# Linear attention block: one-pass normalisation on GpSimd, k weights in halves, out projections five batches behind, Silu for the last two batches

### Which function is being tuned?

```python
xn = layer_norm(x, norm_g, norm_b)
q, k, v = ((xn @ W + b).reshape(B, T, 16, 16) for W, b in ((Wq, bq), (Wk, bk), (Wv, bv)))
q = softmax(q, axis=-1)              # over the 16 features of a head
k = softmax(k, axis=1)               # over the tokens
ctx = einsum('bnhd,bnhl->bhdl', k, v)
y = einsum('bnhd,bhdl->bnhl', q, ctx).reshape(B, T, D)
scale, shift = split(silu(cond) @ emb_W + emb_b, 2)
h = layer_norm(y, sn_g, sn_b) * (1 + scale) + shift
return x + cond * (silu(h) @ out_W + out_b)
```

### Which lines change?

The normalised x and y become one GpSimd operation per tile, (x - mean) * rstd, with no product and offset on VectorE before it; the 1 that the offset held is added in the high and low copies of the transposed x. Weight k is made high and low in two halves of rows, and the first projection of k begins with the high products. Out projections are five batches behind, and those of batches 2 to 7 stand after the last step in five banks. Batches 6 and 7 use the Silu function, with its table loaded after the high copy of batch 5. The statistics of x are taken one batch a step. The load of weight q comes before x of batch 1, and x of batches 2 to 7 waits for weight k to land. coef and bk_part move to GpSimd, as does the low part of weight q.

```diff
-                nc.scalar.activation(xt_hi[:, b % 2, :, :], ps_x[:, :, :], ACT.Identity).then_inc(xt_hi_done, 1)
+                nc.scalar.activation(xt_hi[:, b % 2, :, :], ps_x[:, :, :], ACT.Identity,
+                                     bias=1.0).then_inc(xt_hi_done, 1)
...
+            def normalise_y(b):
+                pool.wait_ge(rstd2_done, b + 1)
+                if b >= 1:
+                    pool.wait_ge(yt_mm, b)
                 for t in range(T):
+                    ins = nc.gpsimd.tensor_scalar(yhat[:, t, :], y[:, t, :], mv2[:, t, 0:1], rstd2[:, t:t + 1],
+                                                  ALU.subtract, ALU.mult)
+                ins.then_inc(yhat_done, 1)
...
+        out_bank = {b: ps_v for b in range(L - LAG + 1)}
+        out_bank.update({L - 4: ps_k, L - 3: halves(ps_t), L - 2: ps_q, L - 1: ps_v})
...
+            for b in range(1, L):
                 project_k(b)
                 transpose_q(b - 1)
-                if b >= 3:
+                if b < LAG:
+                    project_v(b)
+                else:
                     pe.wait_ge(v_done, b)
-                    project_out(b - 3, ps_v)
+                    project_out(b - LAG)
                 if b >= 2:
                     transpose_y(b - 2)
-                if b < L:
-                    transpose_x(b + 1)
-                attend_both(b - 1)
-                project_v(b)
+                transpose_x(b + 1)
+                attend(b - 1)
+                if b >= LAG:
+                    project_v(b)
                 transpose_ek(b)
                 project_q(b)
                 context(b)
 
+            project_k(L)
+            transpose_q(L - 1)
+            transpose_y(L - 2)
+            project_q(L)
+            project_v(L)
+            transpose_ek(L)
+            attend(L - 1)
             transpose_q(L)
+            context(L)
+            pe.wait_ge(v_done, B)
+            project_out(L - 5)
+            attend(L)
+            pe.wait_ge(ek_done, 2 * B)
+            project_out(L - 4)
             transpose_y(L - 1)
+            pe.wait_ge(ek_tok_done, B)
+            project_out(L - 3)
+            pe.wait_ge(q_sh_done, B)
+            project_out(L - 2)
+            pe.wait_ge(s_f_done, 2)
+            pe.wait_ge(y_done, L + 2)
+            transpose_y_last()
+            pe.wait_ge(o_g_done, L - 4)
+            project_out(L - 1)
             pe.wait_ge(eq_done, B)
...
+            project_out_last(0)
+            project_out_last(1)
...
+            nc.scalar.preload_act_table(ACT.Silu)
             act.wait_ge(yt_mm, L)
...
+            for h in range(C):
+                ins = silu_h(s_hi[:, L - 1, h, :], ps_s[:, h, :], 0, h)
+            ins.then_inc(s_hi_done, 1)
+            for h in range(C):
+                silu_h(s_f[:, 0, h, :], ps_s[:, h, :], 0, h).then_inc(s_f_done, 1)
+            for t in range(T):
+                toks = slice(t * P, (t + 1) * P)
+                act.wait_ge(yt_mm, L + t + 1)
+                for h in range(C):
+                    silu_h(s_f[:, 1, h, toks], yt_last[t][:, h, toks], 1, h).then_inc(s_f_done, 1)
```

More of the change, by code:

```diff
@@ L182, in _, with halves @@
             sp.wait_ge(stored, 16 * (L + T))
+        def halves(bank):
+            return bank.rearrange("p a n -> p (a n)").rearrange("p (a n) -> p a n", a=2)
+        out_bank = {b: ps_v for b in range(L - LAG + 1)}
+        out_bank.update({L - 4: ps_k, L - 3: halves(ps_t), L - 2: ps_q, L - 1: ps_v})
+        yt_last = (ps_s, ps_y[:, 1, :].rearrange("p (c n) -> p c n", c=C))
+        out_last = (ps_x[:, 0, :], ps_y[:, 0, 0:D])
         @block.tensor
@@ L211, in row @@
                     ins = mm(dst, coef[:, c:c + 1].to_broadcast([P, P]), w_raw[n][:, c, :],
-                             start=(c == 0), stop=False)
+                             start=(first and c == 0), stop=(c == C - 1))
                 return ins
@@ L227, in row_qv, with project_k0_hi, project_k0_lo @@
                 pe.wait_ge(inv_done, 1)
-                row(n, dst)
-                mm(dst, inv_row[:, :], bqv_row[:, k, :], start=False, stop=True).then_inc(u_mm[n], 1)
+                mm(dst, inv_row[:, :], bqv_row[:, k, :], start=True, stop=False)
+                row(n, dst, False).then_inc(u_mm[n], 1)
+            def project_k0_hi():
+                pe.wait_ge(xt_hi_done, 1)
+                for c in range(C):
+                    pe.wait_ge(w_hi_done["k"], c + 1)
+                    for h in range(C):
+                        mm(ps_k[:, h, :], w_hi["k"][:, c, h * P:(h + 1) * P], xt_hi[:, 0, c, :],
+                           start=(c == 0 and h == 0), stop=False, skip_group_check=True)
+                pe.wait_ge(xt_lo_done, 1)
+                for c in range(C):
+                    for h in range(C):
+                        mm(ps_k[:, h, :], w_hi["k"][:, c, h * P:(h + 1) * P], xt_lo[:, 0, c, :],
+                           start=False, stop=False, skip_group_check=True)
+            def project_k0_lo():
+                for c in range(C):
+                    pe.wait_ge(w_lo_done["k"], c + 1)
+                    for h in range(C):
+                        ins = mm(ps_k[:, h, :], w_lo["k"][:, c, h * P:(h + 1) * P], xt_hi[:, 0, c, :],
+                                 start=False, stop=(c == C - 1), skip_group_check=True)
+                ins.then_inc(k_mm, 1)
             def project_k(b):
@@ L248, in project_k, with project_tok @@
                 ins.then_inc(k_mm, 1)
-            def project_tok(dst, hi, lo, n, t):
+            def project_tok(dst, hi, lo, n):
                 for c in range(C):
-                    mm(dst[:, t, :], hi(c), w_hi[n][:, c, :], start=(c == 0), stop=False)
-                    mm(dst[:, t, :], hi(c), w_lo[n][:, c, :], start=False, stop=False)
+                    mm(dst, hi(c), w_hi[n][:, c, :], start=(c == 0), stop=False)
                 for c in range(C):
-                    ins = mm(dst[:, t, :], lo(c), w_hi[n][:, c, :], start=False, stop=(c == C - 1))
+                    mm(dst, lo(c), w_hi[n][:, c, :], start=False, stop=False)
+                for c in range(C):
+                    ins = mm(dst, hi(c), w_lo[n][:, c, :], start=False, stop=(c == C - 1))
                 return ins
@@ L321, in context, with attend @@
                 ins.then_inc(ctx_mm, 1)
[L323 to L329, removed]
+            def attend(b):
                 pe.wait_ge(eq_done, b + 1)
@@ L333, in attend_both @@
                     pe.wait_ge(den_done, 2)
-                attend(b, 0)
-                ins = attend(b, 1)
-                ins.then_inc(y_mm, 1)
+                for t in range(T):
+                    for h in range(C):
+                        ins = mm(ps_y[:, t, h * HC * W:(h + 1) * HC * W], eq[:, h, t * P:(t + 1) * P],
+                                 ctx_bd[:, h, :, :], start=True, stop=True)
+                    if t == T - 1 or b == L:
+                        ins.then_inc(y_mm, 1)
             def transpose_y(b):
-                pe.wait_ge(yhat_done, 2 * (b + 1))
+                pe.wait_ge(yhat_done, b + 1)
                 if b == 0:
@@ L357, in project_out, with transpose_y_last, project_out_last @@
                     toks = slice(t * P, (t + 1) * P)
-                    ins = project_tok(dst, lambda c: s_hi[:, b % 2, c, toks],
-                                      lambda c: s_lo[:, b % 2, c, toks], "o", t)
+                    ins = project_tok(out_bank[b][:, t, :], lambda c: s_hi[:, b, c, toks],
+                                      lambda c: s_lo[:, b, c, toks], "o")
                 ins.then_inc(o_mm, 1)
[L362 to L368, removed]
+            def transpose_y_last():
+                for t, done in enumerate((yhat_done, yhat1_done)):
+                    pe.wait_ge(done, B if t == 0 else 1)
+                    for h in range(C):
+                        ins = nc.tensor.transpose(yt_last[t][:, h, t * P:(t + 1) * P],
+                                                  yhat_l[:, t, h * P:(h + 1) * P], ident[:, :])
+                    ins.then_inc(yt_mm, 1)
+            def project_out_last(t):
                 pe.wait_ge(s_lo_done, L + t + 1)
                 toks = slice(t * P, (t + 1) * P)
-                project_tok(dst, lambda c: s_hi[:, L % 2, c, toks],
-                            lambda c: s_lo[:, L % 2, c, toks], "o", t).then_inc(o_mm, 1)
+                project_tok(out_last[t], lambda c: s_hi[:, L, c, toks],
+                            lambda c: s_lo[:, L, c, toks], "o").then_inc(o_mm, 1)
             pe.wait_ge(ones_done, 1)
@@ L394, in _ @@
             ins.then_inc(emb_mm, 1)
+            project_v(0)
+            project_q(0)
+            transpose_x(1)
+            transpose_ek(0)
             context(0)
-            for b in range(1, B):
+            for b in range(1, L):
                 project_k(b)
                 transpose_q(b - 1)
-                if b >= 3:
+                if b < LAG:
+                    project_v(b)
+                else:
```

(224 more changed lines are left out.)

268 lines of the change are left out of this document (91 added, 177 removed).

### What did one profiled run look like?

How to read it: one execution, slowest core, us unless ns; L and a number is a source line. 1 busy time by engine, 2 the same in 40 slices (tenths; PEclk the granted TensorE clock), 3 DMA queues, 4 the chain that set the end, 5 groups by cost and what they waited for, 6 DMA issues and landing times.

```text
span 108.3 us, 2055 instructions
## 1 busy us (share of the span) xinstructions
PE 91.7 (85%) x698; PEld 85.4 (79%) x698; DVE 79.0 (73%) x217; ACT 58.8 (54%) x129; POOL 46.2 (43%) x64
## 2 busy tenths in 40 slices
PE   6997889979968999999999999999999949154560
PEld 6975689969958998998999899899989929052540
DVE  0529999599883997689499768958886895840851
ACT  3206465063149765965796577569659657306400
POOL 6122413700799670854349074612724450240040
PEclk9999999999999999999999999999999999995555
DMA  2999970000000000110020002002000200002005
GB/s 72 307 314 368 416 319 8 0 3 0 0 0 6 0 0 3 66 37 0 0 97 3 0 6 97 0 0 98 2 6 0 97 0 0 0 0 97 0 0 194
DMA packets 4187, 7.08 MB, mean 65 GB/s; under 512 B 465, under 2 KB 1873, under 8 KB 4050
## 3 DMA queue, kind: packets, MB, share of 16 engines
q1 hardware_dynamic: 4032, 6.95, 17.8%
q10 hardware_dynamic: 146, 0.02, 0.1%
HBM read 4.87 MB, written 2.10 MB: 64 GB/s over the span
## 4 chain that ended last, share of the span: by engine, by line
PE 36%; issue 22%; DVE 17%; POOL 15%; DMA 5%; POOLq 1%; SPq 1%; ACT 1%; DVEq 0%
DMA x_all<-in_x 5%; PE ps_v L253 4%; POOL x_all L887 4%; PE ps_y L319 3%; POOL rstd L863 3%; PE ps_v L256 3%; PE ps_v L254 3%; PE ps_y L325 3%; DVE st L441 3%; POOL xhat L869 3%; PE ps_x L304 2%; POOL x_all L881 2%; PE ps_x L203 2%; PE ps_k L243 2%; PE ps_q L253 2%
## 5 line engine op out<-in xcount | busy, mean ns | idle before, releaser
L887 POOL TENSOR_TENSOR x_all<-o_g,x_all 128x512 f32<-128x512 f32 x7 | 9.0, 1279 | 24.2 <-DVE o_g L563 24.2
L863 POOL TENSOR_TENSOR rstd<-ve,minus_half 128x2 f32<-128x2 f32 x8 | 5.7, 708 | 15.2 <-DVE ve L540 15.2
L855 POOL TENSOR_TENSOR rstd<-ve,minus_half 128x2 f32<-128x2 f32 (+2 forms) x4 | 4.1, 1018 | 15.5 <-DVE ve L450 15.5
L881 POOL TENSOR_TENSOR x_all<-x_all,gob 128x512 f32<-128x512 f32 x8 | 10.3, 1289 | 0.6
L769 ACT ACTIVATE yhat<-y,nmr,rstd 128x256 f32<-128x256 f32 x14 | 7.7, 594 | 4.8 <-DVE nmr L544 4.8
L762 ACT ACTIVATE eq<-ps_x 128x512 f32<-128x512 f32 x8 | 4.8, 597 | 10.0 <-PE ps_x L304 10.0
L441 DVE BATCH_NORM_STATS2 st<-x_all 128x6 f32<-128x256 f32 x16 | 5.7, 413 | 5.9 <-DMA x_all<-in_x 5.9
L243 PE MATMUL ps_k<-xt_hi,wk_hi 128*128 128x256 f32 x32 | 8.9, 301 | 0.5 <-DVE xt_lo L466 0.5
L466 DVE TENSOR_TENSOR xt_lo<-ps_x,xt_hi 128x512 fp32r<-128x512 f32 x8 | 5.5, 688 | 5.2 <-ACT xt_hi L731 5.2
L869 POOL TENSOR_SCALAR xhat<-x_all,rstd,nmr 128x256 f32<-128x256 f32 x14 | 8.2, 595 | 2.2 <-DVE nmr L459 2.2
L253 PE MATMUL ps_v<-wv_hi,xt_hi 128*128 128x256 f32 x32 | 9.0, 302 | 0.0
(11 more groups left out here) (141 smaller groups left out, 288.6 us busy)
## 6 DMA issues: line engine op xcount, KB each, us to landing
out<-x_all SPq DMA_DIRECT2D x7, 256.0 KB, 2.0
x_all<-in_x SPq DMA_DIRECT2D x1, 1024.0 KB, 9.2
gate_bc<-in_cond SPq DMA_DIRECT2D x1, 1024.0 KB, 10.0
x_all<-in_x SPq DMA_DIRECT2D x2, 256.0 KB, 3.9
emb_sb<-in_emb_W SPq DMA_DIRECT2D x1, 512.0 KB, 6.1
x_all<-in_x SPq DMA_DIRECT2D x1, 512.0 KB, 7.0
wk_raw<-in_Wk SPq DMA_DIRECT2D x1, 256.0 KB, 3.1
wv_raw<-in_Wv SPq DMA_DIRECT2D x1, 256.0 KB, 4.9
```

Source lines behind the costliest of these rows:

```text
L863: nc.gpsimd.tensor_tensor(rstd2[:, :], ve2[:, :], minus_half[:, 0:T], ALU.pow).then_inc(rstd2_done, 1)
L881: nc.gpsimd.tensor_tensor(x_all[:, b, :, :], x_all[:, b, :, :], gob[:, :].unsqueeze(1).to_broadcast([P, T, D]), ALU.add).then_inc(xres_don ...
L887: nc.gpsimd.tensor_tensor(x_all[:, b, :, :], o_g[:, b % 2, :, :], x_all[:, b, :, :], ALU.add).then_inc(res_done, 1)
```

### How long did it take before?

| what | value |
|---|---|
| median of 3 runs | 110.8 us (110.48 to 110.92) |
| profiled execution, its own time | 110.2 us, span 108.3 us |
| TensorE matmul busy | 91.7 us (85%) |
| VectorE busy | 79.0 us (73%) |
| ScalarE busy | 58.8 us (54%) |
| GpSimd busy | 46.2 us (43%) |
| statistics of x, one tile (L441) | 413 ns, 16 of them |
| normalisation of x, one tile on GpSimd (L869) | 595 ns |
| power -1/2 for y on GpSimd (L863) | 708 ns |
| residual addition on GpSimd (L887) | 1279 ns |
| gate of the output on VectorE (L563) | 0.68 us |

### What was expected?

The prediction took TensorE to bound the middle, with nothing full at the end. Savings of 1.0 us (start), 4.1 (loop) and 4.4 (end) sum to 9.5 of 110.8, giving 101.3 us, range 98.5 to 105.0.

### What happened to the run time?

New time over old: 1.039, so slower.

The changed kernel takes 115.0 us (median of 4, 114.4 to 115.4) against 110.7 us before: slower, ratio 1.039 with a 95% interval of 1.034 to 1.044. The profiled execution took 115.0 us, with a span of 113.2 us.

A forecast was written before the change was run, and what follows sets the result against it.

The forecast's parts named there:

- normalising y on GpSimd brings that engine to about 7.1 us a step: In the loop, GpSimd's load with y normalised there: about 7.1 us a step, given within the forecast's way to lose.
- 8.6 were forecast: Loop steps 1 to 4: 8.6 us each, from 9.9 and 9.2 us in steps 1 and 2; 1.1 saved in 3 and 4.
- strongest rival (112 us): GpSimd's in-order queue holds up transposes of x and y: steps keep 9.8 us, end grows 1 us; slower 0.04.
- Removing an out projection from steps 3 and 4 and spreading the statistics saves 4.1 us in the loop: Loop: 1.1 us saved in each of steps 3 and 4, 1.3 and 0.6 in steps 1 and 2; sum 4.1 us.
- the 1.67 us of an out projection: Loop, TensorE: an out projection was said to fill 1.67 us (40.93 to 42.60) of a 9.76 us step.
- The start saves 1.0 us: Start: k weights in halves and the missing product and offset (0.36 us) save about 1.0 us.
- The end saves 4.4 us, by projections that fill the gaps: End: three projections (5.0 us) in gaps, Silu in one pass and a full clock; 4.9 us, of which 4.4 taken.
- The walk through the new order: End: from step 7 at 77.8 to the last VectorE operation, 28.4 us now, about 23.5 us in the new order.

### Why was the prediction wrong?

Forecast was 101.3 us (98.5 to 105.0), 0.94 for faster; measured were 115.0 us against 110.7 before.

The main cause of the outcome is the price of one GpSimd operation. The change writes the normalisations as (x - mean) * rstd, and on GpSimd a 128x256 tile costs 1.23 us in that form where x * rstd + offset cost 0.60 us. With the words multiply and add put in on the same operands and nothing else altered (which times the kernel but does not normalise), the changed kernel took 106.4 us in place of 115.0. A run with mixed pairs measured add-multiply 0.56 us and multiply-subtract 1.23 us; and in the kernel before, a subtract put in place of its add made the tile 1.26 us. So it is the subtract, in either place. On VectorE the subtract and multiply of a tile (0.41 us, L694 after) cost no more than multiply and add (0.41 us, L715 before), so the row of that engine does not warn of it. The Trainium skill, "GPSIMD Engine Reference", section 4.1 "Engine selection", calls one-input operations on GpSimd "roughly line-rate"; the trace agrees roughly for multiply and add (0.56 us against 0.41 us on VectorE) and not for a pair with subtract (three times VectorE's 0.41 us).

Point by point:

- **The step that failed: "normalising y on GpSimd brings that engine to about 7.1 us a step".** The 7.1 us come out as four tiles at 0.595 us, two powers -1/2 (for the normalisations) at 0.71, and 0.73, 1.28 and 1.28 us for the three operations that prepare and add the residual. The forecast took the 0.595 us of a multiply-add tile for a subtract-multiply tile; at the 1.23 us measured the same sum is 9.6 us. In steps 1 to 4, where no out projection is finished and the last of these operations is absent, GpSimd still works 8.4 us. The transposes of y and x on TensorE wait for it, and it waits for the transpose of x before its next tile: together a ring of 9.68 us, and the steps took 9.7 to 9.8 us where 8.6 were forecast. The forecast named this way to lose as its strongest rival (112 us), but gave slower 0.04 in all, and its 7.1 us stand well below the 8.6 us a step that it expected.
- **Removing an out projection from steps 3 and 4 and spreading the statistics saves 4.1 us in the loop.** TensorE's work in a 10 us stretch fell from 9.94 to 8.59 us, but the loop went only from 58.1 to 57.9 us. With multiply and add it took 53.3 us against a forecast of 54.0. That the sum came so near is partly luck: steps 1 to 4 took 8.1, 9.5, 8.9 and 8.9 us where 8.6 each was forecast, about 1 us more in all, and steps 5 and 6, of which it expected nothing, took 8.6 and 9.2 us in place of about 9.7 each. In step 5 the transposes of q no longer follow directly on VectorE's shifted q (before, it ended at 59.68 us and they began at 59.73; with multiply and add, at 63.98 and 64.64). How much of the unforeseen gain this makes was not tested. A smaller slip: the 1.67 us of an out projection holds a gap behind it; one step later it took 1.50 us (50.69 to 52.19).
- **The start saves 1.0 us.** The saving did not show in the changed kernel: from the first maximum of k to the second it took 7.9 us, 7.7 before. With multiply and add it took 6.5 us, and the start 20.9 and 21.8 us in two profiles, 21.1 forecast.
- **The end saves 4.4 us, by projections that fill the gaps.** This was wrong also without the long operation: the end went from 25.6 to 29.7 us, and was 27.2 us with multiply and add. The walk through the new order overlooked that the low part of s (the silu output) of batch 5 is queued on VectorE behind a scaling that waits for GpSimd's normalised y of batch 6, and so holds the PSUM bank that the next transpose needs. TensorE waited 5.3 us and the projections meant for the gap ran behind it at a reduced clock. Moving that one operation ahead took 2.7 us off the changed kernel (112.3 us) and 2.8 us off the one with multiply and add (103.6 us).
- **Rest.** With both altered the kernel takes 103.6 us, 2.3 us above the forecast. In its profile the end is 24.8 us against 21.2, and the start and loop together are as forecast. TensorE waits there 1.4 us for the last normalised y and 2.3 us for the two low parts of the last batch; how much of it could be had was not tried. Nor was a kernel run that has both alterations and normalises rightly.

### What carries over to other kernels?

A price belongs to an engine, a shape and the operations: before a normalisation is rewritten or moved, look for a row with the same pair of operations on the same engine, and where there is none, treat the price as open, above all where the engine would become the second or third busiest. On GpSimd keep a subtract out of a two-operation pass of this kind: add a negated mean and multiply (the pair add-multiply took 0.56 us; the negation is one more small operation, and this form was not run with right values), or multiply and add an offset, as the kernel before did.

An engine with 43% busy time can still be on the chain: walk the ring of queues that runs through it, in the first steps as well as in a steady one. And when work is moved into a gap, check on every engine which operation frees the bank for what comes after the gap.

### What did the runs show of the hardware?

A VectorE operation that reads two SBUF tiles was held up by a GpSimd operation. In the changed kernel the low part of s of the last batch, s_f minus s_hi, both in SBUF, stands twice in the timeline:

```profile
105.09 0.42 DVE L596 TENSOR_TENSOR s_lo<-s_f,s_hi 128x256 fp32r<-128x256 f32 x1
...
106.20 1.27 POOL L877 TENSOR_TENSOR x_all<-o_g,x_all 128x512 f32<-128x512 f32 x1 [2.81 <-DVE o_g L573]
...
106.35 1.40 DVE L596 TENSOR_TENSOR s_lo<-s_f,s_hi 128x256 fp32r<-128x256 f32 x1
```

The first ran while GpSimd was idle and took 0.42 us; the second fell into a residual addition of GpSimd (106.20 to 107.47) and took 1.40 us, until 0.28 us after the addition ended. In the run with multiply and add and the earlier low part of s, both copies took 1.38 to 1.40 us. Before the change the same difference read one tile from PSUM and took 0.42 us, but GpSimd was idle then. The control is another row of the changed kernel, a product of the same shape that reads one tile from PSUM and ran wholly inside such an addition: it took its usual 0.42 us. A tiny operation with one input, in SBUF, was held up as well: 0.89 us, until 0.02 us after the addition, where it took 0.17 us in all eight instances of the kernel before.

```profile
94.41 1.26 POOL L870 TENSOR_TENSOR x_all<-x_all,gob 128x512 f32<-128x512 f32 x1
94.81 0.42 DVE L585 TENSOR_TENSOR y<-ps_y,qrec 128x256 f32<-128x256 f32 x1
...
95.63 1.26 POOL L877 TENSOR_TENSOR x_all<-o_g,x_all 128x512 f32<-128x512 f32 x1
...
96.02 0.89 DVE L557 TENSOR_SCALAR ve<-mv 128x2 f32<-128x2 f32 x1
```

The Trainium skill, "GPSIMD Engine Reference", section 1 "Specifications", lists SBUF interfaces that VectorE and GpSimd share, with contention for VectorE instructions with two SBUF inputs; the rows of s_lo and of y agree. That the Silu path through SBUF costs time by this is argued from the rows and was not tested alone.

The granted clock fell after a single wait. In the changed kernel, after the 5.3 us of waiting in the end, the twelve products of an out projection took 2.7 us (98.39 to 101.09) at a granted clock of 0.50, the lower of the two levels, 1.2 GHz; in the loop of the kernel before they took 1.5 us (50.69 to 52.19). From 103.85 us the clock was 1.00 again. In the kernel before with one subtract a wait of 1.76 us in the loop did the same, again 2.7 us for twelve products.
